# The causal stack's reads issued behind the full attention's writes, in the first layer's rounds

**Trace summary.** One profiled execution on the slowest core, in us unless ns is written; L12 is line 12 of the kernel. 1 busy time (PEld: TensorE's weight loads), 2 busy tenths in 40 slices (PEclk: granted clock), 3 DMA queues, 4 the chain that ended last, 5 costly groups with the idle time before them and its releaser, 6 DMA issues.

```text
span 2181.8 us, 54904 instructions
## 1 busy us (share of the span) xinstructions
PE 1820.8 (83%) x18978; PEld 1224.3 (56%) x18978; DVE 1539.4 (71%) x4778; ACT 1161.7 (53%) x2321; POOL 1345.3 (62%) x1553
## 2 busy tenths in 40 slices
PE   3878879888888898888898888898889898888763
PEld 1444445555555555555566666666666666656553
DVE  3556766666766666666688898888889889887500
ACT  3455556565656565655555555555555555554421
POOL 3345554556665655565667777777777777766523
PEclk9789889898989898989999999999999999998966
DMA  4244454645454554554555555555556555555464
GB/s 159 91 150 146 133 188 142 191 152 164 147 172 153 148 159 149 153 168 135 167 160 149 174 155 168 150 175 148 168 153 175 154 167 162 162 156 149 133 175 116
DMA packets 320162, 339.04 MB, mean 155 GB/s; under 512 B 29584, under 2 KB 269584, under 8 KB 319888
## 3 DMA queue, kind: packets, MB, share of 16 engines
q1 hardware_dynamic: 295536, 316.71, 46.9%
q0 software_dynamic: 22528, 16.79, 4.3%
q10 hardware_dynamic: 1824, 2.02, 0.3%
HBM read 218.72 MB, written 115.87 MB: 153 GB/s over the span
## 4 chain that ended last, share of the span: by engine, by line
PE 33%; POOL 15%; DVE 15%; DMA 15%; SPq 13%; issue 6%; ACT 2%; POOLq 0%; DVEq 0%; ACTq 0%
PE side L1005 19%; DMA c_stack<-terms_c 12%; PE pair L1005 10%; SPq L420 7%; DVE maxima L899 5%; SPq L427 4%; POOL probs_c L599 4%; POOL whole L638 3%; PE side L1016 3%; POOL rows_by_expert L628 2%; DVE z_f L782 1%; POOL p_rstd L536 1%; POOL xm L611 1%; POOL l_rstd L536 1%; DMA w_tile<-in_experts 1%
## 5 line engine op out<-in xcount | busy, mean ns | idle before, releaser
L899 DVE TENSOR_REDUCE maxima<-pair 128x4 f32<-128x1024 f32 (+1 forms) x384 | 461.2, 1219 | 122.2 <-PE pair L1005 117.5
L599 POOL TENSOR_SCALAR_AFFINE_SELECT probs_c<-probs_c 128x512 f32<-128x512 f32 (+1 forms) x384 | 319.3, 846 | 277.2 <-ACT probs_c L737 268.5
L737 ACT ACTIVATE probs_c<-pair 128x1024 f32<-128x1024 f32 x384 | 373.0, 1023 | 96.1 <-PE pair L1005 93.1
L1005 PE MATMUL pair<-c_stack 48*128 48x256 bf16 (+3 forms) x4096 | 324.5, 256 | 31.4 <-ACT probs_c L737 19.1
L662 ACT ACTIVATE probs_f<-pair 128x1024 f32<-128x1024 f32 x256 | 261.2, 1024 | 167.7 <-PE pair L1005 163.4
L1005 PE MATMUL pair<-qmask_b,halves_b 64*128 64x256 bf16 (+1 forms) x1536 | 197.8, 341 | 124.4 <-DMA c_stack<-terms_c 90.3
L752 ACT ACTIVATE hidden<-side,w_tile 128x128 f32<-128x128 f32 x704 | 201.1, 369 | 185.7 <-PE side L1005 184.5
L638 POOL DMA_INDIRECT whole<-y_by_expert,place x128 | 207.3, 1619 | 108.4 <-DMA whole<-acc_parked 73.4
L1005 PEld LDWEIGHTS pair<-c_stack 48*128 48x128 bf16 (+1 forms) x4096 | 171.5, 99 | 144.7 <-ACT probs_c L737 42.1
L1005 PE MATMUL side<-x_tile_t,w_tile 128*128 128x128 f32 x1408 | 232.5, 316 | 10.2 <-ACT x_tile_t L746 10.2
L1005 PE MATMUL side<-probs_c,values_c 128*32 128x256 f32 (+1 forms) x4096 | 213.8, 353 | 19.4 <-POOL probs_c L599 18.2
(11 more groups left out here) (167 smaller groups left out, 3486.9 us busy)
## 6 DMA issues: line engine op xcount, KB each, us to landing
w_tile<-in_experts SPq DMA_DIRECT2D x176, 578.0 KB
c_stack<-terms_c SPq DMA_DIRECT2D x256, 192.0 KB
f_stack<-terms_f SPq DMA_DIRECT2D x128, 192.0 KB
terms_c<-qk_part_h SPq DMA_DIRECT2D x128, 192.0 KB
terms_c<-qk_part_m SPq DMA_DIRECT2D x128, 128.0 KB
x_tile<-rows_by_expert SPq DMA_DIRECT2D x176, 64.0 KB
y_by_expert<-y_tile SPq DMA_DIRECT2D x176, 64.0 KB
terms_c<-qk_part_l SPq DMA_DIRECT2D x128, 64.0 KB
```

The source lines that it names most:

```text
L599: nc.gpsimd.affine_select(block_, block_, [[0, V if part < 2 else 2 * V], [1, P]], ALU.is_ge, zero, base=0, channel_multiplier=-1).then_in ...
L737: nc.scalar.activation(dst.rearrange("p (j i) q -> p i j q", i=2), pair(name, n)[:].rearrange("p i (j q) -> p i j q", q=w), ACT.Exp).then_ ...
L899: nc.vector.reduce_max(maxima[:, c, :].rearrange("p (i j) -> p i j", i=2)[:, :, j:j + nj], ps[:].rearrange("p i (j k) -> p i j k", j=nj), ...
L1005: return nc.tensor.matmul(o, lhs_t, rhs, start=start, stop=stop, skip_group_check=over)
```

**Timings so far.**

| | before |
|---|---|
| time, median of 3 runs | 2172.51 us |
| time of the profiled execution | 2183.65 us |
| its span | 2181.8 us |
| mean granted TensorE clock | 0.912 |
| TensorE matmul busy | 1820.8 us (83%) |
| VectorE busy | 1539.4 us (71%) |
| GpSimd busy | 1345.3 us (62%) |
| ScalarE busy | 1161.7 us (53%) |
| DMA | 339.04 MB, 155 GB/s |

**Reference program.**

```python
# full attention, 16 heads of 8
x_centered = xh - jnp.mean(xh, axis=1, keepdims=True)
corr = jax.nn.softmax(jnp.einsum('bthd,bThd->bhtT', x_centered, x_centered), axis=-1)
out = jnp.einsum('bhtT,bThd->bthd', corr, xh)
...
# causal attention
latent = layernorm(x @ Wdkv.T, ln_g, ln_b)
q = apply_rope(q); k = apply_rope(k)
scores = jnp.einsum('bhqd,bhkd->bhqk', q, k) / np.sqrt(HEAD_DIM)
attn = jax.nn.softmax(jnp.where(causal, scores, -jnp.inf), axis=-1)
...
# experts
top = jnp.argmax(x @ gate_w.T + gate_b, axis=-1)
h = jax.nn.relu(jnp.einsum('btd,ehd->bteh', x, W1) + b1)
...
x = x + full(layernorm(x));  x = x + ffn(layernorm(x))
x = x + band(layernorm(x));  x = x + ffn(layernorm(x))
```

**Change tried.** SyncE's list for the first layer's rounds has `qkr` in second place instead of ninth. The lists of the other rounds stay, and so do all waits and transfers.

```diff
 ORDER_A = {
     ...
-    "sp": "fw ts0 tl0 md xload gl fr fs qkr park ts1 keep tl1 ts2 tl2 qkw",
+    "sp": "fw qkr ts0 tl0 md xload gl fr fs park ts1 keep tl1 ts2 tl2 qkw",
 }
```

**Forecast.** TensorE was taken to set the first layer's pace, stalling once a round for the causal stack. Of 3.3 us stall plus 3.4 us clock, 4 were expected over 29 rounds: 116 us, so 2056 us, range 2000 to 2125.

**After the run.** Run time went down by 4.0%.

The changed kernel takes 2091.08 us (median of 4 runs, 2088.86 to 2100.28), the kernel before 2175.78 us (4 runs, the three told above among them). The ratio is 0.9603, with a 95% interval of 0.9576 to 0.963. The profiled executions have spans of 2098.5 and 2181.8 us, 83.3 us apart; the changed kernel's was the slowest of its four.

The account below looks back on a forecast made before the run.

Parts of the forecast that it names:

- the stall goes and nothing worse comes: First layer: causal reads fit SyncE's idle gap after a 1 to 2 us wait, arriving some 15 us before use.
- the full attention's stack lands within 1 us of its use: First layer: the full attention's reads, now last to land, arrive within 1 us of TensorE's need.
- the clock is a second part of the stall's price: Behind TensorE's first-layer stall the clock falls to about 0.58 for 8.3 us; up to 3.4 us a round given back.
- small waits stay: TensorE's small waits for VectorE and ScalarE remain, one reason to expect 4 of 6.7 us a first-layer round.
- 29 rounds gain 4 us each: The new order acts in 29 first-layer rounds at 4 us each, 116 us in all.
- The best case: All 6.7 us a first-layer round gained, stall and clock together: a time near 1990 us.
- The way to the other side: Row of maxima queues behind the causal reads; TensorE stalls mid-round 4 us instead of 3.3, some 2195 us; slower: 0.06.

**Why the prediction was right, and where it was off.**

**The main cause.** TensorE stood still once in every first-layer round, at the first matmul, for the causal stack (queries and keys of the causal attention, read back from DRAM by SyncE's last reads of the round): 71.5 us over the 22 rounds that carry expert tiles. With the reads moved ahead, behind the full attention's writes, that wait is zero. It had cost twice: TensorE's idle time fell by 41.5 us in these rounds, and the clock, whose mean had been 0.50 to 0.79 in the 4 us behind each stall, was at 1.00 throughout in 13 of the 22 (in none before), so that the same 7446 matmuls took 29.8 us less. The sum, 71.3 us, is 86% of the 83.3 us between the two profiled spans. With the stall merely filled with matmuls and the reads left in their old place, the kernel took 2154.85 instead of 2180.43 us: that part is the clock. The forecast was 2056 us in a range of 2000 to 2125; the measured 2091.08 us lies in the range, and the gain is 85 us where 116 were forecast.

**That the stall goes and nothing worse comes** was right. The forecast was that SyncE would stand 1 to 2 us for the landing of the causal writes and issue the reads into its idle gap; it stood 1.0 us, and the gap held them. In that round 9.3 us were left between the reads' last issue and the row of maxima; over the first-layer rounds it was 2.5 to 11.1 us.

**That the full attention's stack lands within 1 us of its use** was right for the stack, for which no wait appears, but the forecast left out a second user of that landing, ScalarE, which may fill the shift rows' buffer again only once they have landed. It waited for that in the kernel before as well, 36.3 us over the 22 rounds against 36.8 us after; what changed is that TensorE now felt it, with waits of 3.9 us in all instead of 1.0, and of up to 1.8 us. With the causal reads put just ahead of the full attention's instead, it became the limit: 131 us of TensorE's waits, and 2274.14 us instead of 2180.43.

**That the clock is a second part of the stall's price** was right; the size was off. Up to 3.4 us a round were counted, on the reading that 8.3 us at 0.58 of the clock hold 4.9 us of work at full clock. But TensorE was busy for only 7.51 of those 8.3 us (3.51 + 4.00), which makes 3.1 us at most, and the busy time fell by 1.35 us a round in the 22 rounds. The low clock was not gone from all of them (mean 0.96, not 1.00), and matmuls do not all follow it: a group of 8 matmuls of the experts takes 2.07 us at the lower level and 1.16 at the higher, the 32 of the causal values 1.98 to 2.27 and 1.51, and work that waits for ScalarE or VectorE not at all.

**That small waits stay** was right, and they cost a large part of the stall's idle time. Of 71.5 us of stall only 41.5 us of idle time went. The normalized input of the projections, `zr`, which VectorE makes, now came late in 16 of the 22 rounds (14.0 us), the causal probabilities on ScalarE cost 22.7 instead of 14.0 us, and three waits for the row of maxima 7.5 us. That VectorE and ScalarE are the next limit is likely from this, but no run tried it.

**That 29 rounds gain 4 us each** is the step that came out too large: the mean over the 28 rounds measured is 2.6 us (73.7 us in all). The 22 rounds with tiles gave 3.2 us each. The six ahead of them gave 0.4 each: their stall was 1.9 to 3.5 us, and two of them had a new wait for the row of maxima, of 1.4 and 2.0 us, with the clock down to 0.80, so that they grew from 32.2 to 33.8 and from 31.8 to 34.4 us. The rows that the sum used were all from rounds with tiles. With 2.6 instead of 4 the sum is 2172.5 - 29 x 2.6 = 2097 us, against 2091 measured. The best case had a slip of its own: 29 x 6.7 off 2172.5 is 1978 us and not 1990.

**The way to the other side**, that the row of maxima (8 KB that SyncE writes into the causal stack in mid-round) queues behind the causal reads and TensorE stalls for it, is real and was rare here. In the changed kernel TensorE waited for the row in five first-layer rounds, 10.9 us in all. These are rounds in which the row followed close on the causal reads, 2.5 to 5.8 us behind their last issue; in all others but one (5.8 us, no wait) it was 6.7 us or more. In four of the five a clearing write of 2.3 MB had gone out 12 to 15 us ahead of the row, as in this round of the changed kernel, SyncE's issues and then TensorE's matmul:

```profile
378.89 0.65 SPq L513 DMA_DIRECT2D y_by_expert<-blank  x1
...
384.40 4.36 SPq L420 DMA_DIRECT2D c_stack<-terms_c  x4
...
392.70 1.47 SPq L427 DMA_DIRECT2D c_stack<-max_t  x2
```

```profile
401.39 0.45 PE L1005 MATMUL pair<-c_stack 49*128 49x256 bf16 x4 [3.96 <-DMA c_stack<-max_t]
```

The clearing write is issued at 378.89, the causal reads by 388.8, the row by 394.2, and it lands at about 401.4. That the clearing write is the reason is argued from the coincidence in four of five rounds, and the one first-layer clearing write with no wait behind it belongs to the round at 5.8 us; no run took it away. That causal reads close ahead of the row do make it late was shown: with the reads moved directly ahead of it, TensorE waited for the row in 23 rounds and the kernel took 2169.89 us against 2180.43 before, nearly all of the gain lost. The forecast had put this way at 4 us a round in place of the old 3.3, some 2195 us; the wait measured 3.1 us a round (71.9 us in 23 rounds).

What stays open: 10.0 us of the difference lie behind the last of the 22 rounds, in rounds of the second layer, whose instruction order didn't change, and 3.8 of them in the last stretch of some 130 us. The matmuls there took 13.1 us less, at a clock of 0.95 against 0.94. About half of the rounds are equal to 0.1 us; the others differ by up to 1.5 us in either direction, mostly where one kernel held 1.00 and the other had 0.94. Why is not settled; executions of the changed kernel alone differ by as much (2088.86 to 2100.28 us).

**What to carry to other kernels.**

A queue that one engine fills in a fixed order is a schedule: look for the transfer whose source is ready long before it is issued, and for a gap on the issuing engine in which both the issue and the bytes fit, clear of small urgent transfers as well as of large ones. Three places for the same four reads gave 2091, 2170 and 2274 us, and all three removed the wait that the profile had named. Price a stall of TensorE together with the lower clock behind it, from the busy time of the same matmuls, and take the price per round from each kind of round, not from one.

**What the runs showed of the hardware.**

- An idle stretch of 3.1 us on TensorE was followed by 8.3 us at a granted clock of 0.60 and then 0.57. Filling such stretches with matmuls of no use made the kernel 26 us faster. Behind the filler, remaining waits of 1.01 to 1.56 us were each followed by a fall towards 0.50, waits of 0.20 to 0.85 us in four of eight cases.
- The clock also fell with no long wait. In a round of the changed kernel no wait was over 0.85 us, yet TensorE was busy 2.63 of 3.50 us, with the clock at 1.00, and then 3.13 of 3.50 us at 0.56. That the short waits did it is read from this one round, and no run tried it. Columns as above:

```profile
640.00:643.50 3.50, 2.63 (x28) 1.64 (x28) 2.28 (x8) 3.43 (x5) 2.06 (x4) 1.00 0.72 210
643.50:647.00 3.50, 3.13 (x22) 1.91 (x19) 2.92 (x8) 2.27 (x3) 3.05 (x4) 0.56 1.02 305
```

- A transfer of 8 KB was used 5.8 to 7.2 us after its last issue in three rounds in which four reads of 192 KB had been issued shortly ahead of it, in the same queue or in another one. In the kernel before, with no such read issued in the 24 us ahead, it was in time 2.3 us behind its issue (621.38 to 623.63). SyncE's issue and TensorE's first matmul with the row:

```profile
619.89 1.49 SPq L427 DMA_DIRECT2D c_stack<-max_t  x2
```

```profile
623.63 0.28 PE L1005 MATMUL pair<-c_stack 49*128 49x256 bf16 x1
```
